# One decoder layer on one core: v projected behind q and k, score masks over two PSUM banks, one product for the swapped rotary halves, and the context factor in the decay matrix

**Profile.** How to read it: one execution, slowest core, us unless ns; L and a number is a source line. 1 busy time by engine, 2 the same in 40 slices (tenths; PEclk the granted TensorE clock), 3 DMA queues, 4 the chain that set the end, 5 groups by cost and what they waited for, 6 DMA issues and landing times.

```text
span 347.3 us, 7282 instructions
## 1 busy us (share of the span) xinstructions
PE 281.4 (81%) x2319; PEld 218.8 (63%) x2319; DVE 261.5 (75%) x735; ACT 198.8 (57%) x525; POOL 169.9 (49%) x245
## 2 busy tenths in 40 slices
PE   2667999999999999999987521137999999999992
PEld 2333667666667666676765311113599999999992
DVE  1855889999999999999976338776367887788761
ACT  2232456666666756667544226560297779777960
POOL 4234466766666676666554300001427545745243
PEclk9967999999999999999999655555899999999998
DMA  7999100121111011122010010000146869777422
GB/s 219 277 281 367 41 15 21 36 56 53 54 53 33 21 54 54 54 56 55 18 38 16 14 40 1 1 0 4 52 148 159 271 191 261 195 244 217 94 26 28
DMA packets 23448, 33.18 MB, mean 96 GB/s; under 512 B 2440, under 2 KB 18572, under 8 KB 23308
## 3 DMA queue, kind: packets, MB, share of 16 engines
q1 hardware_dynamic: 20572, 29.08, 27.8%
q0 software_dynamic: 2848, 3.75, 6.3%
HBM read 27.26 MB, written 5.56 MB: 95 GB/s over the span
## 4 chain that ended last, share of the span: by engine, by line
PE 72%; DVE 15%; issue 3%; ACT 3%; DMA 2%; POOL 2%; POOLq 1%; SPq 0%; ACTq 0%; DVEq 0%
PE mm L708 9%; PE mm L774 6%; PE mm L754 5%; PE tp L623 5%; PE mm L899 4%; PE sc L721 4%; PE sc L885 4%; PE sc L887 4%; PE sc L886 4%; PE mm L901 4%; PE mm L900 4%; PE sc L681 4%; PE mm L745 3%; DVE hits L1218 3%; PE mm L783 3%
## 5 line engine op out<-in xcount | busy, mean ns | idle before, releaser
L485 POOL DMA_INDIRECT out<-yo,idx x16 | 33.2, 2076 | 41.1 <-DVE yo L1309 38.9
L471 POOL DMA_INDIRECT xg<-rows,idx x16 | 19.9, 1243 | 47.0 <-DVE idx L1280 38.8
L423 POOL TENSOR_SCALAR spread<-mv 112x1 f32<-112x1 f32 x48 | 14.0, 292 | 50.0 <-DVE mv L993 48.5
L708 PE MATMUL mm<-wqkv,xnT 128*112 128x512 f32 x64 | 34.7, 669 | 2.7 <-ACT xnT L510 2.7
L899 PE MATMUL mm<-w_hi,h_hi 128*112 128x256 f32 x128 | 36.5, 286 | 0.0
L1092 DVE TENSOR_TENSOR sm<-sc,tab 112x448 f32<-112x448 f32 x64 | 35.5, 613 | 0.6 <-PE sc L721 0.5
L900 PE MATMUL mm<-w_lo,h_hi 128*112 128x256 f32 x128 | 35.8, 280 | 0.0
L901 PE MATMUL mm<-w_hi,h_lo 128*112 128x256 f32 x128 | 35.8, 280 | 0.0
L885 PE MATMUL sc<-x_hi,w_hi 128*128 128x224 f32 x128 | 35.1, 274 | 0.5 <-DVE x_lo L1288 0.5
L887 PE MATMUL sc<-x_hi,w_lo 128*128 128x224 f32 x128 | 35.2, 275 | 0.0
L886 PE MATMUL sc<-x_lo,w_hi 128*128 128x224 f32 x128 | 35.1, 274 | 0.0
(11 more groups left out here) (194 smaller groups left out, 801.9 us busy)
## 6 DMA issues: line engine op xcount, KB each, us to landing
w1s<-w SPq DMA_DIRECT2D x8, 1024.0 KB, 7.2
w2s<-w SPq DMA_DIRECT2D x8, 1024.0 KB, 5.4
cx<-ctx_patches SPq DMA_DIRECT2D x16, 224.0 KB, 2.9
rows<-xr SPq DMA_DIRECT2D x16, 115.5 KB, 1.9
out<-xs SPq DMA_DIRECT2D x16, 112.0 KB, 2.5
xs<-x SPq DMA_DIRECT2D x3, 448.0 KB, 8.2
b2r<-b SPq DMA_DIRECT2D x1, 896.0 KB, 12.3
wqkv<-wqkvT SPq DMA_DIRECT2D x1, 768.0 KB, 5.1
```

Source lines behind the costliest of these rows:

```text
L485: pool.indirect_dma_start(out_rows, bass.IndirectOffsetOnAxis(ap=idx[:, h, e:e + 1], axis=0), yo[:, e % EU, h, :], None, compute_op=ALU.ad ...
L708: last = pe.matmul(mm[0][0:T, 0:2 * D], xnT[:, j % 2, c, :], wqkv[:, c, 0:2 * D], start=(c == 0), stop=(c == KD - 1))
```

**Starting point.**

| | before |
|---|---|
| median of 3 runs (lowest to highest) | 346.33 us (345.75 to 348.43) |
| the profiled execution: time, span | 349.08 us, 347.3 us |
| PE busy, share of the span | 281.4 us, 81% |
| VectorE (DVE) busy | 261.5 us, 75% |
| ScalarE (ACT) busy | 198.8 us, 57% |
| GpSimd (POOL) busy | 169.9 us, 49% |
| mean granted TensorE clock | 0.907 of full speed |

**Computes.**

```python
# attention, on the layer norm of x
q, k, v = x @ Wq.T, x @ Wk.T, x @ Wv.T          # 16 heads of 16
x1, x2 = halves of a head                        # rotary, on q and on k
rot = concatenate([x1 * c - x2 * s, x1 * s + x2 * c])
q, k = elu(rot(q)) + 1, elu(rot(k)) + 1
K_sum = running sum of k;  KV = running sum of k (x) v
y = (q . KV) / max(q . K_sum, 1e-6)              # causal; then y @ Wo.T, added to x
# context layer, on the layer norm of x
h = rmsnorm(embeds, g_res) @ W_in.T + b_in
h_patch = rmsnorm(patch_embeds, g_init)          # row factor rsqrt(mean square + eps), times g
out = depool(h_patch)[plug] + h                  # depool: decaying causal sum; added to x
```

**Modification.** Four edits. The v projection stands on TensorE right behind that of q and k, ahead of the scores and the two transposes, and ScalarE copies v out ahead of the copy of the transposed x1 in place of behind it. The causal mask is applied by two products of 896 elements a row, each over two PSUM banks, in place of four of 448; the masked scores are laid out by bank, and the waits are counted in halves. The swapped halves of the rotary step are multiplied by the sines in one product that reads the halves in reversed order, in place of two. The root mean square factor of a context row is no longer multiplied into the row on GpSimd; ScalarE applies it as the scale of its copy of the decay matrix, whose rows belong to the same context positions, and GpSimd is left with the product by g_init.

```diff
@@ -206,7 +206,7 @@
         vp = sb("vp", [T, STEP, H, 2, DH])
         qpad = sb("qpad", [128, 2, 2, 2, T])
         kT = sb("kT", [128, 2, 2, T])
-        sm = sb("sm", [T, 2, H, T])
+        sm = sb("sm", [T, 2, 4, 4, T])
         qk = sb("qk", [T, D])
         den = sb("den", [T, H])
         den1 = sb("den1", [T, H])
@@ -275,7 +275,8 @@
 
         tp = [pb(f"tp{i}", [128, 512]) for i in range(2)]
         mm = [pb(f"mm{i}", [128, 512]) for i in range(2)]
-        sc = [pb(f"sc{i}", [128, 512]) for i in range(4)]
+        sc_all = pb("sc_all", [128, 4 * 512])
+        sc = [sc_all[:, i * 512:(i + 1) * 512] for i in range(4)]
         tpb = tp[1][:].bitcast(BF16)
 
 
@@ -346,13 +347,13 @@
         steps = const("steps").rearrange("p (r c) -> p r c", c=CAND)
 
 
-        mask = causal.rearrange("s (c e t) -> s c e t", c=1, e=1).to_broadcast([T, 2, 2, T])
-
-        def raw(q):
-            return sc[q][0:T, 0:4 * T].rearrange("s (c e t) -> s c e t", c=2, e=2)
-
-        def masked(j, q):
-            return sm[:, j % 2].rearrange("s (c q e) t -> s c q e t", c=2, q=4)[:, :, q]
+        mask = causal.rearrange("s (q h t) -> s q h t", q=1, h=1).to_broadcast([T, 2, 4, T])
+
+        def raw(half):
+            return sc_all[0:T, half * 1024:(half + 1) * 1024].rearrange("s (q n) -> s q n", q=2)[:, :, 0:4 * T].rearrange("s q (h t) -> s q h t", t=T)
+
+        def masked(j, half):
+            return sm[:, j % 2, 2 * half:2 * half + 2]
 
 
         @block.sync
@@ -452,11 +453,7 @@
                     pool.tensor_scalar(cxms[:, j:j + 1], cxss[:, j:j + 1], 1.0 / DG, EPS_RMS, ALU.mult, ALU.add).then_inc(cxms_ready, 1)
                     pool.wait_ge(cxms_ready, k + 1)
                     pool.tensor_tensor(cxr[:, j:j + 1], cxms[:, j:j + 1], const("minus_half")[0:T], ALU.pow).then_inc(cxr_ready, 1)
-                    pool.wait_ge(cxr_ready, k + 1)
-                    pool.sem_inc(pool_passed, 1)
-                    pool.tensor_scalar(hp[0:T, j, :], cx[:, j, 0:D], cxr[:, j:j + 1], None, ALU.mult).then_inc(cxn_ready, 1)
-                    pool.wait_ge(cxn_ready, k + 1)
-                    pool.tensor_tensor(hp[0:T, j, :], hp[0:T, j, :], ginit[:], ALU.mult).then_inc(hp_ready, 1)
+                    pool.tensor_tensor(hp[0:T, j, :], cx[:, j, 0:D], ginit[:], ALU.mult).then_inc(hp_ready, 1)
 
             slots(pool, slot)
 
@@ -510,7 +507,8 @@
                     act.activation(xnT[:, p].rearrange("p k t -> p (k t)"), tp[0][:, 0:KD * T], ACT.Copy).then_inc(xnT_ready, 1)
                 if has(k - 1):
                     act.wait_ge(dep_full, k)
-                    act.activation(dep[0:T, (j + 1) % 2, :], tp[1][0:T, 0:T], ACT.Copy).then_inc(dep_ready, 1)
+                    act.wait_ge(cxr_ready, k)
+                    act.activation(dep[0:T, (j + 1) % 2, :], tp[1][0:T, 0:T], ACT.Copy, scale=cxr[:, (j + 3) % STEP:(j + 3) % STEP + 1]).then_inc(dep_ready, 1)
                 if has(k):
                     act.wait_ge(ends_full, k + 1)
                     act.activation(is_end[:], tp[0][0:T, 0:T], ACT.Sign).then_inc(ends_read, 1)
@@ -521,6 +519,13 @@
                 if has(k):
                     need(act, ld_cx[j], (k // STEP + 1) * 16 if isinstance(k, int) else (k - j + STEP) * (16 // STEP))
                     act.activation(cxsq[:, j, :], cx[:, j, :], ACT.Square, accum_out=cxss[:, j:j + 1]).then_inc(cxss_ready, 1)
+                if has(k + 2):
+                    if isinstance(k, int) and k == -2:
+                        act.wait_ge(vzero_ready, 1)
+                    act.wait_ge(v_full, k + 3)
+                    for e in range(2):
+                        act.activation(vp[:, (j + 2) % STEP].rearrange("t (a e) f d -> t a e f d", e=2)[:, :, e, e, :],
+                                       mm[1][0:T, 0:D].rearrange("t (a e d) -> t a e d", e=2, d=DH)[:, :, e, :], ACT.Copy).then_inc(v_ready, 1)
                 if has(k - 1) and not (isinstance(k, int) and k >= B - 2):
                     act.wait_ge(t2_full, k)
                     act.activation(x1nT[:, (j + 1) % 2].rearrange("p k t -> p (k t)"), tp[0][:, 0:KD * T], ACT.Copy).then_inc(x1nT_ready, 1)
@@ -530,13 +535,6 @@
                 if has(k - 1) and isinstance(k, int) and k >= B - 2:
                     act.wait_ge(t2_full, k)
                     act.activation(x1nT[:, (j + 1) % 2].rearrange("p k t -> p (k t)"), tp[0][:, 0:KD * T], ACT.Copy).then_inc(x1nT_ready, 1)
-                if has(k + 2):
-                    if isinstance(k, int) and k == -2:
-                        act.wait_ge(vzero_ready, 1)
-                    act.wait_ge(v_full, k + 3)
-                    for e in range(2):
-                        act.activation(vp[:, (j + 2) % STEP].rearrange("t (a e) f d -> t a e f d", e=2)[:, :, e, e, :],
-                                       mm[1][0:T, 0:D].rearrange("t (a e d) -> t a e d", e=2, d=DH)[:, :, e, :], ACT.Copy).then_inc(v_ready, 1)
                 if has(k + 3) and not (isinstance(k, int) and k == SLOT0):
                     normalise(0, k + 3, (j + 3) % STEP, xn[:, 0, (j + 3) % STEP, :])
                 if has(k + 2):
@@ -659,7 +657,7 @@
             def key_sum(k, j):
                 if has(k + 1):
                     need(pe, phi_ready, k + 2)
-                    need(pe, sm_ready, k * 4)
+                    need(pe, sm_ready, k * 2)
                     pe.matmul(sc[0][0:T, 0:D], causal, phi[:, (j + 1) % 2, D:2 * D], start=True, stop=True).then_inc(ksum_full, 1)
 
             def turn_x(k, j):
@@ -676,7 +674,7 @@
                     pe.wait_ge(ld_w, 16 * W_LOADS)
                     pe.wait_ge(win_ready, 1)
                 need(pe, yT_ready, b + 1)
-                need(pe, sm_ready, (b + 1) * 4)
+                need(pe, sm_ready, (b + 1) * 2)
                 for c in range(KD):
                     last = pe.matmul(sc[2][0:T, 0:D], yT[:, j % 2, c, :], wo[:, c, :], start=(c == 0), stop=(c == KD - 1))
                 last.then_inc(wo_full, 1)
@@ -756,7 +754,7 @@
             def router(k, j):
                 if has(k - 2):
                     need(pe, x2nT_ready, k - 1)
-                    need(pe, sm_ready, k * 4 + 2 if has(k) else B * 4)
+                    need(pe, sm_ready, k * 2 + 1 if has(k) else B * 2)
                     for c in range(KD):
                         last = pe.matmul(sc[1][0:T, 0:E], x2nT[:, j % 2, c, :], wsr[:, c, :], start=(c == 0), stop=(c == KD - 1))
                     last.then_inc(rt_full, 1)
@@ -766,13 +764,13 @@
                     if half == 0:
                         need(pe, rope_done, at_most_all(k + 3))
                     qs = (2 * half, 2 * half + 1)
-                    need(pe, sm_ready, k * 4 + qs[1] + 1)
+                    need(pe, sm_ready, k * 2 + half + 1)
                     for c in range(2):
                         for e in range(2):
                             for q in qs:
                                 h = c * 8 + q * 2 + e
                                 last = pe.matmul(mm[0][32 * q:32 * q + 32, c * T:(c + 1) * T], vp[:, j, h].rearrange("t f d -> t (f d)"),
-                                                 sm[:, j % 2, h, :], start=(e == 0), stop=(e == 1))
+                                                 sm[:, j % 2, q, c * 2 + e, :], start=(e == 0), stop=(e == 1))
                     if half == 1:
                         last.then_inc(pv_full, 1)
 
@@ -810,10 +808,10 @@
                     context_in(k, j)
                     context_rows(k, j)
                     return
+                project_v(k, j)
                 scores(k, j)
                 turn_x1(k, j)
                 turn_x2(k, j)
-                project_v(k, j)
                 if isinstance(k, int) and k == -2:
                     keep_array(18)
                 context_in(k, j)
@@ -998,9 +996,7 @@
 
             cos = const("cos").rearrange("t (a d) -> t a d", a=1).to_broadcast([T, 2 * H, DH])
 
-            def sin(i):
-                half = const("sin")[:, i * DH // 2:(i + 1) * DH // 2]
-                return half.rearrange("t (a d) -> t a d", a=1).to_broadcast([T, 2 * H, DH // 2])
+            sin = const("sin").rearrange("t (a i d) -> t a i d", a=1, i=2).to_broadcast([T, 2 * H, 2, DH // 2])
 
             heads = "t (h d) -> t h d"
 
@@ -1076,8 +1072,7 @@
                     dve.tensor_tensor(rot_a[:, p].rearrange("t (h d) -> t h d", d=DH), src.rearrange("t (h d) -> t h d", d=DH), cos, ALU.mult)
                     halves = src.rearrange("t (h i d) -> t h i d", i=2, d=DH // 2)
                     turned = rot_b[:, p].rearrange("t (h i d) -> t h i d", i=2, d=DH // 2)
-                    dve.tensor_tensor(turned[:, :, 0, :], halves[:, :, 1, :], sin(0), ALU.mult)
-                    dve.tensor_tensor(turned[:, :, 1, :], halves[:, :, 0, :], sin(1), ALU.mult).then_inc(rope_done, 1)
+                    dve.tensor_tensor(turned, halves[:, :, ::-1, :], sin, ALU.mult).then_inc(rope_done, 1)
 
             def first_places(k, j):
                 patch_ends()
```

(14 more changed lines are left out.)

**Predicted.** TensorE and VectorE were taken as both nearly full in a slot; 0.28 to 0.3 us over 13 full slots gives 3.8 us, filling and draining perhaps 0.5 more, so from 346.33 to 342.0 us, range 338.8 to 345.2.

**Effect.** New time over old: 0.9931, so faster.

The changed kernel takes 345.12 us, the median of 20 runs, beside 347.38 us for the kernel before in the same session. The ratio is 0.9931, with a 95% interval of 0.9910 to 0.9952. The ratio leaves out the two slowest runs of the changed kernel (348.26 and 349.32 us). It is faster by 0.7%, or 2.4 us of the 346.33 us that the prediction started from; I had forecast 4.3 us.

What follows compares the result with a forecast made beforehand.

Steps and rivals of the forecast that it cites:

- The shorter GpSimd list lies off the path: GpSimd, relieved of the context factor: its shorter list was to change nothing in the slot, so no gain was counted.
- TensorE gains about 0.3 us a slot: TensorE's context product: was to start at about 116.2 us, not 116.48, gaining about 0.3 of the 0.57 us wait.
- Earlier work on TensorE takes away its 0.21 us wait: VectorE's wait for the output projection: 0.21 us a slot was to go, shortening VectorE's slot too by about 0.28 us.
- VectorE gains little by its own edits ... only the 0.07 remains: VectorE's rotary step and masks: rotary saves 0.07 us; the masks' 0.17 us is lost waiting for the exponential before phi.
- The rival: VectorE's reversed or two-bank reads run slower: 0.5 us more a slot against 0.3 gained, 349 us; no separate chance given.
- The slots of the filling and draining: Slots outside the 13 full ones: were to give perhaps 0.5 us more in all.

**Why the gain was half of the forecast.**

The direction was right, and the size was not: 0.7% (2.4 us) against 4.3 us forecast, or 0.13 us a slot against 0.28 to 0.30. Two causes of about equal size took the missing 0.15 to 0.17 us. The first is that one of the four edits works against the others. The move of the context factor from GpSimd to ScalarE costs 0.06 to 0.08 us a slot within the change: the slot is 10.16 us with it, 10.09 without it, and 10.07 where it stands but GpSimd's product by g_init is held back until phi is done (phi is the operation that makes elu + 1 of the rotated q and k). The whole time is 0.9893 of that before without it and 0.9931 with it, though those two intervals overlap slightly. Alone on the kernel before it made the slot 0.11 us longer, at a ratio of 1.0024 (1.0003 to 1.0046). The second is that the gain of the other three edits was sized too large: they gave 0.20 us a slot together, and not 0.28 to 0.30.

| slot, us | |
|---|---|
| before | 10.29 |
| v move alone | 10.26 |
| masks and rotary product alone | 10.25 |
| v move, masks and rotary product | 10.09 |
| context factor alone | 10.40 |
| all four (the change) | 10.16 |
| all four, product by g_init held until phi is done | 10.07 |
| all four, softmax products behind the q and k copies | 10.07 |

Step by step:

- **"The shorter GpSimd list lies off the path": this step failed.** GpSimd's list is off the path, but its timing is not. Without the product by the factor, the product by g_init (two inputs in SBUF) starts one operation earlier, at 117.36 us in the timeline after, and runs beside phi on VectorE, which also has two inputs in SBUF. Phi takes 0.908 us in the mean, against 0.795 beside the former one-input product and 0.67 and 0.69 in two filling slots with GpSimd idle. With the product held back until phi was done, phi took 0.692 us and the slot fell to 10.07 us. The Trainium skill, page "SBUF — State Buffer", section "Who interferes with whom", states that a VectorE instruction with two SBUF inputs contends with a GpSimd instruction that reads SBUF. The Trainium skill, page "SBUF — State Buffer", section "Summary: rules for kernel authors", states that the second of the two to issue is blocked until the first has finished. These traces agree on who contends: beside GpSimd's two-input sum of the rotary step, the masks, which read PSUM and SBUF, kept their pace (1.078 to 1.080 us each). On the length they agree only in part: with the context factor moved alone, VectorE's scan grew from 0.38 to 0.90 us behind a product that began 0.08 us earlier, but beside the one-input product of 0.97 us phi lost only about 0.1 us, though it ran beside it for nearly its whole length.
- **How phi reaches the slot.** VectorE forms the softmax's reciprocal behind phi, ScalarE waits for it ahead of its copies of q and k, and TensorE's decay rows need the copy of k. They held the chain for 0.39 and 0.33 us in the changed kernel and 0.20 before. With ScalarE's list reordered, so that the copies of q and k no longer wait for the reciprocal, the slot was 10.07 us at the same long phi. There another loop, from GpSimd's rotary sum over phi to the next such sum, took 10.10 us and was the chain that ended last, so phi has not become free.
- **"TensorE gains about 0.3 us a slot": the mechanism was right, the size too large.** The wait for the copy of v (0.57 us a slot) gave way to one for the x1 copy of 0.32 us. Where nothing else held TensorE, the slot was 10.07 to 10.09 us, so this term is worth 0.20 to 0.22 us. I had estimated 116.2 us for the start of the context product in place of 116.48, that is 0.28 us. Counted from the start of the q and k products, it started at 4.61 us in place of 4.84, so 0.23 us came. The sum let the product start at the end of the x1 copy; in the trace 0.12 us pass between the two.
- **"Earlier work on TensorE takes away its 0.21 us wait": this step failed too.** The wait stood in about half of the slots and not in each (2.4 us in 7 waits before), and with the v move alone it stayed as it was (2.4 us in 7). It closes a loop: add of the output projection, rotary step, masks, products with v, context rows, next output projection, next add. In the kernel with the v move alone it went round in 6.62 + 0.95 + 2.72 = 10.29 us. The v move takes nothing out of it, and alone it gave 0.03 us a slot.
- **"VectorE gains little by its own edits ... only the 0.07 remains": wrong in the use of the saving.** I set the 0.17 us of the masks aside because phi waits for the exponential. That wait is real (2.2 us in 12 waits), but the masks release TensorE's products with v before phi comes; their saving shortens the loop above. VectorE's two edits alone gave only 0.04 us, for TensorE's wait for v stood (7.4 us in 13 waits). Together with the v move they gave 0.20 us, nearly three times the sum of the parts. The rotary step was sized right: the first mask started 1.19 us behind the first rotary product (1.27 before). The masks saved 0.12 us and not 0.17: they took 2.08 us (2.20 before). With both taken out, the loop comes to about 10.09 us, an estimate from 10.29, 0.08 and 0.12, and 10.09 us is what the kernel with these three edits measured. No run separates the masks from the rotary product.
- **The rival** (the reversed read or the reads over two banks being slower on VectorE) did not happen: the reversed product takes 0.680 us, as the plain one of its size does (0.683), and a mask over two banks 1.080 us, where the two that it replaces took 0.612 us each.

The slots of the filling and draining were to give perhaps 0.5 us; 0.7 us of the span came from outside the 12 slots, 0.1 ahead of them and 0.6 behind. What stays open: what these 0.6 us are made of, and how far a slot length varies between executions, as each comes from one profile.

**What to carry to other kernels.**

Where two engines are both nearly full, look for every loop that closes in one stage, with its length, before pricing a part: a part that shortens one of two equal loops shows nothing until the other is shortened too. An engine off the path that gets less to do starts its next operation earlier; look in the timeline what that operation will then run beside, and on which engine, above all for GpSimd's and VectorE's operations with two SBUF inputs. And where the first slots run at a granted clock that varies between executions, compare the length of a steady slot, not spans.

**What the runs showed of the hardware.**

- Which operation pays was decided by less than 0.1 us. With GpSimd's product starting 0.08 us ahead of the scan, the scan took 0.90 us; with the product starting 0.05 us behind it, the scan kept 0.38 us, and the product took 0.85 in place of 0.73 us. (The times of GpSimd's operations are rough.)
- One VectorE instruction over 896 elements in two PSUM banks kept the pace of the shorter ones: two of them ran in 2.08 us, four of 448 elements in 2.20 us. Reading the rotary halves in reversed order cost nothing (680 ns against 683).
- The scale by a column in ScalarE's copy of 112x112 elements lengthened it from 0.263 to 0.354 us. No run shows that this cost time here.
- Ahead of 39.5 us the granted TensorE clock was 0.83 of full speed in the profile after, 0.87 before and 1.00 in the run with the masks and the rotary product alone, and the fourth product of q and k started at 39.55, 39.64 and 35.88 us.
